# Graph attention on one core: mask by casting transfer and clamp, 9 of 16 steps summed in PSUM, masks and products laid two steps at a time

## What was changed

- `adj` is loaded by GpSimd's queue with a cast from int32 to bf16 (`load`), still 16 items a block and four slots. GpSimd's list has these issues between its other work.
- Masks are 0 or 1 instead of signs. ScalarE makes them only for block 0 (`sign`, without its bias). From block 1 on VectorE makes them, two items in one instruction, `min(adj, 1)` (`make_mask`), into a ring of six quarters (`QRING`; a quarter is four items, 2048 columns).
- In 7 of each 16 steps (`D_OF_16`, "D steps") VectorE clamps as before. In the other 9 ("summed steps") ScalarE first writes the score, a ReLU of `a8row` plus a column bias, into the PSUM bank (`score`, four steps ahead), TensorE's mask matmuls add to it, and the exponential reads PSUM (`exp_step`). VectorE has no part in these.
- There are five `mb` banks and three for sums. The masks run three steps ahead (`LEAD`). TensorE's list has, for every second g, the masks of g+3 and g+4 and then the products of g-1 and g.
- `open_block` is gone. GpSimd adds the mean for empty rows to the saved sums (`empties`) and makes the squares; VectorE reduces them (`fin_squares`). The sums are saved in two halves, at steps 2 and 3 of the next block.
- Row maxima, row statistics, the Newton root and the rest stay; their places in the lists change (`dve_block`).

```diff
+    QRING = 6
+    D_OF_16 = (0, 2, 4, 6, 9, 11, 13)
+    BANKS, LEAD, AHEAD = 5, 3, 4
+    SAVE_AT, TANH_AT = (2, 3), 41
...
-        adj_sb = sb("adj_sb", [P, R, QW], I32)
-        s_sb = sb("s_sb", [P, (NQ + 1) * R * QW], BF16)
+        adj_sb = sb("adj_sb", [P, R * QW], BF16)
+        s_sb = sb("s_sb", [P, QRING * R * QW], BF16)
...
+            return (2 * b + pair) % 3 * 512
...
+            return g % 16 in D_OF_16
...
+            def load(first, n):
+                for item in range(first, min(first + n, NB * NQ * R)):
+                    b, k, r = item // (NQ * R), item // R % NQ, item % R
+                    if item >= R:
+                        wait_mask(pool, item - R)
+                    G.dma_start(adj_sb[:, r * QW:(r + 1) * QW],
+                                adj[b * BLK + r * P:b * BLK + (r + 1) * P, k * QW:(k + 1) * QW]
+                                ).then_inc(adj_in[r], 16)
...
+            def empties(done):
+                pool.wait_ge(flag_ok, done)
+                if done == 1:
+                    pool.wait_ge(mu_out, 1)
+                chain(G.tensor_tensor(fm[:, :, :], over_tiles(musum[:, :]), over_rows(flag[:, (done - 1) % 2, :], DV),
+                                      ALU.mult))
+                pool.wait_ge(acc_out, 2 * done)
+                G.tensor_tensor(acc_sb[:, :, :], acc_sb[:, :, :], fm[:, :, :], ALU.add).then_inc(acc_ok, 1)
...
+                G.tensor_tensor(sq[:, :, :], vb[:, :, :], vb[:, :, :], ALU.mult).then_inc(sq_ok, 1)
...
+            pool.wait_ge(x_in[NCH - 3], 16)
+            load(0, 4)
+            pool.wait_ge(mx_ok, 1)
+            G.partition_all_reduce(mxg[:, 0:3], mx[:, 0:3], P, RMAX).then_inc(mxg_ok, 1)
+            load(4, 16)
+            diagonals(0)
+            load(20, 4)
+            for b in range(NB):
+                item = (b + 1) * NQ * R
+                if b > 0:
+                    empties(b)
+                load(item + 8, 2)
+                if b > 0:
+                    weighted(b)
+                load(item + 10, 4)
+                if b > 0:
+                    root(b)
+                load(item + 14, 4)
+                if b > 0:
+                    finish(b)
+                load(item + 18, 4)
+                if b + 1 < NB:
+                    diagonals(b + 1)
+                load(item + 22, 2)
...
+            def score(g):
+                b, j = g // ST, g % ST
+                act.wait_ge(a8_in[b % 2], b // 2 * 16 + 16)
+                if g < BANKS:
+                    act.wait_ge(bits_ok, 1)
+                elif is_d(g - BANKS):
+                    act.wait_ge(t_ok, d_upto(g - BANKS + 1))
+                else:
+                    act.wait_ge(exp_ok, g - BANKS + 1)
+                nc.scalar.activation(mb[g % BANKS][:, :], a8row[:, b % 2 * BLK:b % 2 * BLK + BLK], ACT.Relu,
+                                     bias=rbias[:, j:j + 1]).then_inc(score_ok, 1)
+            def exp_step(g):
+                j = g % ST
+                if is_d(g):
+                    act.wait_ge(t_ok, d_upto(g + 1))
+                    source, offset = t_sb[:, d_upto(g) % 3, :], bias[:, j:j + 1]
+                else:
+                    act.wait_ge(summed, a_upto(g + 1))
+                    source, offset = mb[g % BANKS][:, :], pbias[:, j:j + 1]
+                if g >= 4:
+                    act.wait_ge(pv_ok, g - 3)
+                nc.scalar.activation(p_sb[:, g % 4, :], source, ACT.Exp, bias=offset).then_inc(exp_ok, 1)
+            def save_acc(b, pair):
+                if pair == 0:
+                    act.wait_ge(first_ok, b + 1)
+                    act.wait_ge(vb_ok, b + 1)
+                else:
+                    act.wait_ge(pv_ok, (b + 1) * ST)
...
+                    exp_step(g)
+                    if b > 0 and j in SAVE_AT:
+                        save_acc(b - 1, SAVE_AT.index(j))
+                    if g + AHEAD < NB * ST and not is_d(g + AHEAD):
+                        score(g + AHEAD)
...
+                wait_used(dve, item // R)
+                V.tensor_scalar(mask_at(item // R, r, 2), adj_sb[:, r * QW:(r + 2) * QW], 1.0, None, ALU.min
+                                ).then_inc(signs, 1)
...
+                dve.wait_ge(masked, d + 1)
+                if d >= 3:
+                    dve.wait_ge(exp_ok, d_at(d - 3) + 1)
+                V.scalar_tensor_tensor(t_sb[:, d % 3, :], a8row[:, b % 2 * BLK:b % 2 * BLK + BLK], nb8[:, j:j + 1],
+                                       mb[g % BANKS][:, :], ALU.max, ALU.add).then_inc(t_ok, 1)
...
+                counted(V.tensor_reduce(fs[:, 11, :], sq[:, :, :], AX_X, ALU.add))
...
+                for k in range(NQ):
+                    for slot in range(len(D_OF_16)):
+                        step(b * ST + k * SQ + D_OF_16[slot])
+                        item = (b + 1) * (NQ * R) + 4 * k + 2
...
+                        if b + 1 < NB and (k, slot) == (3, 3):
+                            row_stats(b + 1, 0)
+                            row_stats(b + 1, 1)
+                        if b + 1 < NB and (k, slot) == (3, 4):
+                            row_stats(b + 1, 2)
+                        if slot in (0, 2, 4, 6):
+                            next_max(item + slot // 2)
+                        if slot in (1, 5):
+                            make_mask(item + 2 if slot == 1 else item + 4)
+                        if b == 0 and slot == 3 and k < 2:
+                            next_max(NQ * R + k)
...
+            for item in (NQ * R, NQ * R + 2):
+                make_mask(item)
...
+            def mask_step(g):
+                b, j = g // ST, g % ST
+                if j == 0:
+                    pe.wait_ge(diag_ok, b + 1)
+                if g == BANKS - 1:
+                    pe.wait_ge(mu_out, 1)
+                if not is_d(g):
+                    pe.wait_ge(score_ok, a_upto(g + 1))
+                elif g >= BANKS and is_d(g - BANKS):
+                    pe.wait_ge(t_ok, d_upto(g - BANKS + 1))
+                elif g >= BANKS:
+                    pe.wait_ge(exp_ok, g - BANKS + 1)
                 for r in range(R):
+                    last = T.matmul(mb[g % BANKS][:, r * P:(r + 1) * P],
+                                    mask_at(g // SQ, r)[:, j % SQ * P:(j % SQ + 1) * P],
+                                    diag[:, b % 2 * BLK + r * P:b % 2 * BLK + (r + 1) * P],
+                                    start=(is_d(g) and r == 0), stop=True, skip_group_check=True)
+                last.then_inc(masked if is_d(g) else summed, 1)
...
+            def product_step(g):
+                b, j = g // ST, g % ST
+                pe.wait_ge(exp_ok, g + 1)
+                for pair in range(2):
+                    if j == 0 and b > 0:
+                        pe.wait_ge(acc_out, 2 * b - 2 + pair)
+                    for r in (2 * pair, 2 * pair + 1):
+                        c = bank_of(b, pair) + r % 2 * DV
+                        last = T.matmul(acc[:, c:c + DV], p_sb[:, g % 4, r * P:(r + 1) * P], v[:, j, :],
+                                        start=(j == 0 and r % 2 == 0), stop=True, skip_group_check=True)
+                    if pair == 0 and j == ST - 1:
+                        last.then_inc(first_ok, 1)
...
-                    if j + LEAD < ST:
-                        transpose_step(j + LEAD, parity, b * ST + (j + 1))
...
-                    if j >= LAG:
-                        product_step(b, j - LAG, parity)
...
+            TOTAL = NB * ST
+            for g in range(LEAD):
+                mask_step(g)
+            for g in range(0, TOTAL + LAG, 2):
+                for ahead in (g + LEAD, g + LEAD + 1):
+                    if ahead < TOTAL:
+                        mask_step(ahead)
+                for behind in (g - LAG, g - LAG + 1):
+                    if 0 <= behind < TOTAL:
+                        product_step(behind)
...
```

More of the change, by code:

```diff
@@ L262, in _ @@
                 load_x(b - 2)
-                items(b)
+                scores(b)
             for b in range(NB - 3, NB):
@@ L366, in _ @@
+            empties(NB)
+            weighted(NB)
+            root(NB)
+            finish(NB)
         @block.scalar
         def _(act):
[L368 to L378 removed]
@@ L397, in squares, with sign @@
-            def squares(done):
-                act.wait_ge(vb_ok, done + 1)
-                for r in range(R):
-                    nc.scalar.activation(sq[:, r, :], vb[:, r, :], ACT.Square, accum_out=fs[:, 11, r:r + 1]
-                                         ).then_inc(ss_ok, 1)
+            def sign(item):
+                r = item % R
+                act.wait_ge(adj_in[r], 16 * (item // R + 1))
+                nc.scalar.activation(mask_at(item // R, r), adj_sb[:, r * QW:(r + 1) * QW], ACT.Sign
+                                     ).then_inc(signs_act, 1)
@@ new lines, in make_mask, with next_max @@
+            def make_mask(item):
+                if item >= NB * NQ * R:
+                    return
+                r = item % R
```

(26 more changed lines are left out.)

420 lines of the change are left out of this document (160 added, 260 removed).

## The program it belongs to

```python
h = jnp.maximum(_layernorm(x, axis=-1), 0.0)
x_tan = _logmap0(h)                       # arctanh(|h|) * h / |h|, |h| clipped
wh1 = x_tan @ a[:D]; wh2 = x_tan @ a[D:]
e = jax.nn.leaky_relu(wh1 + wh2.T, 0.2)   # 8192 x 8192
scores = jnp.where(adj > 0, e, -9e15)
attention = jax.nn.softmax(scores, axis=1)
out = x + _proj(_expmap0(attention @ x_tan))
```

## The kernel as it stood

| | |
|---|---|
| median of 3 runs | 1380.5 us (1380.42 to 1381.14) |
| profiled execution | 1381.31 us, span 1379.5 us |
| PE / PEld busy | 1299.3 / 1263.1 us (94% / 92%) |
| DVE busy | 1310.5 us (95%) |
| ACT busy | 1226.1 us (89%) |
| POOL busy | 221.4 us (16%) |
| transfers | 289.44 MB, mean 210 GB/s |
| mean granted clock of TensorE | 0.986 |

### Profiler output for the unedited kernel

How to read it: one execution, slowest core, us unless ns; L and a number is a source line. 1 busy time by engine, 2 the same in 40 slices (tenths; PEclk the granted TensorE clock), 3 DMA queues, 4 the chain that set the end, 5 groups by cost and what they waited for, 6 DMA issues and landing times. The chain is left out here.

```text
span 1379.5 us, 32360 instructions
## 1 busy us (share of the span) xinstructions
PE 1299.3 (94%) x12738; PEld 1263.1 (92%) x12738; DVE 1310.5 (95%) x1952; ACT 1226.1 (89%) x1565; POOL 221.4 (16%) x318
## 2 busy tenths in 40 slices
PE   7759999999999999999999999999999999999996
PEld 7659999999989999998999999998999999899996
DVE  8899999999999999999999999999999999999763
ACT  5789899898989989898998989898998989899663
POOL 0000003021211202121210212121030212112011
PEclk9969999999999999999999999999999999999998
DMA  7686755766665566565666566666556666665000
GB/s 244 234 356 215 256 186 191 261 215 237 215 237 207 184 263 233 217 228 212 224 223 224 212 234 228 222 218 248 197 198 254 219 232 218 234 215 176 2 2 24
DMA packets 65560, 289.44 MB, mean 210 GB/s; under 512 B 5440, under 2 KB 30080, under 8 KB 32640
## 3 DMA queue, kind: packets, MB, share of 16 engines
q1 hardware_dynamic: 65408, 287.38, 57.7%
HBM read 283.12 MB, written 4.24 MB: 208 GB/s over the span
## 5 line engine op out<-in xcount | busy, mean ns | idle before, releaser
L765 PE MATMUL acc<-v,p_sb 128*128 128x129 f32 x8192 | 1137.2, 282 | 7.8 <-ACT p_sb L385 7.8
L765 PEld LDWEIGHTS acc<-v,p_sb 128*128 128x128 f32 x8192 | 994.9, 192 | 10.6 <-ACT p_sb L385 10.6
L385 ACT ACTIVATE p_sb<-t_sb,bias 128x512 f32<-128x512 f32 x1024 | 689.2, 715 | 97.5 <-DVE t_sb L619 60.9
L619 DVE SCALAR_TENSOR_TENSOR t_sb<-a8row,nb,mb 128x512 f32<-128x512 f32 x1024 | 709.8, 741 | 39.4 <-PE mb L751 28.1
L584 DVE CUSTOM_DVE_ANT_0 junk<-s_sb,brow 128x2048 bf16<-128x2048 bf16 x248 | 566.2, 2283 | 0.3 <-DMA brow<-b_rows_dram 0.3
L377 ACT ACTIVATE s_sb<-adj_sb,half 128x2048 bf16<-128x2048 int32 x256 | 509.6, 1990 | 21.5 <-PE mb L751 11.2
L751 PE MATMUL mb<-diag,s_sb 128*128 128x128 bf16 x4096 | 397.2, 220 | 30.8 <-DVE t_sb L619 22.3
L751 PEld LDWEIGHTS mb<-diag,s_sb 128*128 128x128 bf16 x4096 | 306.9, 98 | 60.7 <-DVE t_sb L619 43.0
L343 POOL TENSOR_TENSOR ob<-vb,fs 128x512 f32<-128x512 f32 x16 | 16.7, 1042 | 313.1 <-DVE fs L647 313.1
L313 POOL TENSOR_TENSOR diag<-identb,rs 128x512 bf16<-128x512 bf16 x16 | 16.7, 1041 | 304.8 <-DVE rs L612 304.8
L321 POOL TENSOR_TENSOR vb<-acc_sb,fs 128x512 f32<-128x512 f32 x16 | 16.7, 1042 | 252.4 <-DVE fs L624 252.4
(11 more groups left out here) (101 smaller groups left out, 265.7 us busy)
## 6 DMA issues: line engine op xcount, KB each, us to landing
adj_sb<-in_adj_dram SPq DMA_DIRECT2D x256, 1024.0 KB, 4.8
v<-in_x_dram SPq DMA_DIRECT2D x8, 512.0 KB, 7.2
a8row<-a_rows_dram SPq DMA_DIRECT2D x16, 256.0 KB, 5.1
xb<-in_x_dram SPq DMA_DIRECT2D x16, 256.0 KB, 3.4
out_dram<-ob SPq DMA_DIRECT2D x16, 256.0 KB, 2.2
brow<-b_rows_dram SPq DMA_DIRECT2D x4, 512.0 KB, 6.6
avec<-in_att_dram SPq DMA_DIRECT2D x2, 0.5 KB, 3.5
a_rows_dram<-tr_a SPq DMA_DIRECT2D x1, 32.0 KB, 3.8
```

What stands on the lines that cost most here:

```text
L385: nc.scalar.activation(p_sb[:, j % 4, :], t_sb[:, j % 4, :], ACT.Exp, bias=bias[:, j:j + 1]).then_inc(exp_ok, 1)
L619: V.scalar_tensor_tensor(t_sb[:, j % 4, :], a8row[:, b % 2 * BLK:b % 2 * BLK + BLK], nb8[:, j:j + 1], mb[j % 4][:, :], ALU.max, ALU.add).t ...
L765: last = T.matmul(sums_of(r, parity), p_sb[:, j % 4, r * P:(r + 1) * P], v[:, j, :], start=False, stop=True, skip_group_check=True)
```

## Expected

VectorE (79.4 us a block) bounds 15 blocks, TensorE the last; afterwards TensorE: start 105.5 + 1,024 steps x 1.142 (1169.4) - 0.9 + edges 9.6 + tail 14.7 = 1298.3 span, so 1299 us, range 1280 to 1362 (own range 1280 to 1325).

## On the chip

Run time went down by 4.2%.

The changed kernel takes 1322.87 us (median of 4 runs, 1320.94 to 1324.15) against 1380.82 (1380.42 to 1381.7) beside it: a ratio of 0.9578, 95% interval 0.9562 to 0.9595. The forecast was faster, 1299 us within 1280 to 1362; the direction and the range held, the size was 24 us too good. The forecast's own range, 1280 to 1325, holds the result by 2 us only. The profiled execution has a span of 1322.4 us, where the sum had 1298.3: 24.1 us have to be found.

The account below looks back on a forecast made before the run.

Parts of the forecast that it names:

- What bounds it: Whole kernel: VectorE bounds 15 blocks at 79.4 us before the change; afterwards TensorE does, at 73.1 a block.
- VectorE's sum: VectorE per block after the change: 65.6 us with 4,096-element masks at 1.15 each, 74.1 with masks at 2.21.
- ScalarE's sum: ScalarE per block: 36 scores at 0.61 us (22.0), 64 exponentials (39.0), saves and tanh 1; 62 us, hidden under TensorE.
- Loads: Item loads on GpSimd's queue: at least 9 us between issue and mask, against 4.8 us for an item to land.
- Block edges: TensorE's waits at block edges, such as a late score stopping the products queued behind its mask: 0.6 us each, 9.6 in all.
- The start: Before the first product: 105.5 us instead of 102.48, including +2.5 for items 4 to 7 loaded beside the broadcast row.
- The tail: After the last product: GpSimd's sum and squares and VectorE's reduction come in, ScalarE's squares go; 14.7 us instead of 13.4.
- the first rival: TensorE's order: pairing steps does nothing, the pace stays 1.17 us a step, 1328 us; chance 0.12.
- slow masks in a row: TensorE's masks: eight in a row do not hold the pace of four; 1387 us, or 1343 at half; chance 0.12.
- VectorE as the bound: VectorE stays the bound: masks at 2.21 us, GpSimd operations ahead of row maxima; 77.7 a block, 1360 us; chance 0.15.
- GpSimd's issue: GpSimd's issuing of loads becomes the bound, over 1.3 us of own work each; 1559 us at 2 us; chance 0.08.
- slow casting: Casting transfers do not keep up, slowing TensorE above 4.6 us an item; 1514 us at 5.5; chance 0.08.

Follow-up runs that it names:

- the single-step kernels: Masks and products one step at a time instead of two: on the changed kernel 1331.8 us; with earlier block loads and early signs too, 1327.06 against 1301.76 in pairs.

## Looking back

### Why the prediction was right, and by how much not

- **What bounds it.** Right. VectorE left the path and TensorE took it, at 2.29 us for two steps (2.284 in the sum). The 0.056 of a return, read from one gap of the earlier trace rows, was measured again by the single-step kernels: 1.17 against 1.145 a step, 0.05 a return.
- **VectorE's sum.** Right: a mask of 4,096 takes 1.27 in the mean (1.15 taken, 2.21 the bound); 142.32 of 160 us busy.
- **ScalarE's sum.** The score was put at 0.61; 680 ns is the recorded length, which overlaps its neighbour as the exponential's does. Its busy share (136.35 of 160, 63 us of a 74.4-us block) is near the forecast 62.
- **Loads: this step failed.** I wrote that every load has at least 9 us between issue and mask, and set against it the 4.8 us of a single item. The load above had 6.3 (529.53 to 535.81), since GpSimd reaches it only after a root whose operations row maxima stretch. The first two of the next four had 9.4, the room that I had counted on, and were late by 0.8: the ten loads issued between 520 and 560 us took 4.9 to 12.7 us to land, 9.0 in the median. So two terms failed, the room of the one and the landing of both. I had priced that stretch only as GpSimd's time, 4 to 10 us a block, where the order mattered: what stands in the queue ahead of a load is late for it. The Trainium skill ("DMA: Bandwidth & Descriptors", "Anatomy of one DMA — SWDGE (gpsimd) path") fits 2.0 us plus the bytes at 436 GB/s for one such transfer, 3.2 us for 512 KB as an estimate; here the median was 7.7 and the shortest 4.8, with others in flight.
- **Block edges.** Sized at 0.6 a block, 9.6 in all, from the 31 waits of the earlier trace rows (which are about sixteen places, each counted as weight load and as product). The early loads took 16.3 off the whole, and 1.3 us of such waits were left. The mechanism that I had named for them (a late score stops both products queued behind its mask) is the one seen, with a load as its cause, which I had excluded; the 1 to 2 us of room that I had computed did not hold a mask that came 1.2 us late.
- **The start.** The 2.5 us for loads beside the broadcast row were mis-sized: the row maximum starts 9.2 us late, of which earlier signs and held-back loads recovered 4.5 in the end.
- **The tail.** 15.7 against 14.7.
- **Rivals.** The number alone would speak for the first rival: its 1328 is nearer to 1322.87 than my 1299. The trace and the single-step kernels decide against it. Pairing without effect, slow masks in a row, VectorE as the bound, GpSimd's issue and slow casting are out: 2.29 a pair, 0.45 for eight masks, 1.27 a mask, 547 ns for a median issue, 2.79 us of engine time an item. For the 81 ns a piece of the Trainium skill ("TensorE: Matmul & The Clock Gate", "Back-to-back issue gap") the trace has 56 in runs of eight (0.45 us / 8); the measurement decides.

With the loads early and part of the start undone the kernel takes 1301.8 us, 2.8 above the forecast. That it comes so near is in part luck: its loop takes 1177.4 us (106.16 to 1283.61), where 512 pairs at 2.2875 (four of them run from 538.62 to 547.77 in the kernel after), less 0.9, make 1170.3; so 7.1 of the 9.6 allowed for block edges were spent. The edges took little of it (masks waited 1.2 us for scores between 200 and 1200 us); most went at the start, 3.26 us in the stall at 114.79 and more to the lower clock before it (a granted clock of 0.50 between 104 and 108 us, 1.2 GHz).

### What to carry to other kernels

When a transfer moves to another engine's queue, price its place in that queue: write down what stands ahead of it at its worst, add the landing time of as many transfers as are issued together, and compare with the moment at which the consumer wants it. A faster order on the bounding engine asks for everything sooner (here by 2.5 us), so a margin that was enough before it may not be enough after. And a wait that shows at one consumer is not cured there: with the scores moved ahead, the same lateness came back at the save.

### What had not been expected of the hardware

GpSimd's first computing operation behind loads in the start began 7.75, 8.71 and 8.20 us after the last issue in three kernels, though its inputs were ready 5.9 to 7.2 us before; in the blocks it began 3.7 us after four loads (545.27 + 2.85 to 551.86 in the kernel after), as soon as its input came. What sets the late ones apart stands in GpSimd's own queue: a pair of MODIFY_POOL_CONFIG ahead of the maximum over the partitions, and another ahead of the first diagonal, each behind the loads in order. They run at 51.2, 94.5 and 93.8 us in the three kernels, and the operation begins 7.8, 8.7 and 8.1 us later. In the kernel before, whose GpSimd issues no loads, the diagonal's pair runs at 53.1, 44 us ahead of its operation. When VectorE makes the first diagonal the pair moves to block 1 (165.7), and the late start moves with it: the diagonal there begins at 176.34, 5.2 us after its input. So the lateness goes with this change of configuration behind loads, and not with loads as such. No run takes the change away, and what it does in that time stays open; an earlier pair, at 1.3 us, is followed by its operation within 0.1.

VectorE, too, can be the one that is held: a row maximum, 2.28 us in every row of before, took 3.24 in the single-step kernel, where GpSimd's addition of the output had started first.

```profile
543.44 1.27 POOL L381 TENSOR_TENSOR ob<-ob,xb 128x512 f32<-128x512 f32 x1
543.62 3.24 DVE L627 CUSTOM_DVE_ANT_0 junk<-s_sb,brow 128x2048 bf16<-128x2048 bf16 x1
```

The Trainium skill ("SBUF — State Buffer", "Who interferes with whom") says that whichever starts first has the shared ports for its whole instruction; these two rows agree, while the earlier trace rows had shown only GpSimd as the one that waits.
